# Ten of nineteen pipeline turns written as a register loop instead of straight-line code

## The chip, the cores and the metric

The kernel runs on one core of a Trainium2 chip. The metric is the device time in microseconds (us) of one execution. A core has five engines that run side by side, each with its own instruction stream: TensorE (PE in the rows; PEld are its weight loads), VectorE (DVE), ScalarE (ACT), GpSimd (POOL) and SyncE (SP), which here only issues DMA transfers. An engine has a sequencer, which reads the stream, handles waits, jumps and register operations itself and passes the rest on; rows of a sequencer have a q behind the engine's name (PEldq, DVEq). The engines meet only through semaphores.

## The reference

Four blocks are applied one after the other to x of shape (16, 256, 256), all conditioned on a vector for each of the 16 batches:

```python
def A0(x):   # L0: an adapter whose weights are generated from the condition
    down = relu(einsum('bld,bnd->bln', x, Wd + dWd) + bd)
    return x + einsum('bln,bdn->bld', down, Wu + dWu) + bu
def A1(x):   # L1: a layer norm with a gate
    return ((x - mean) * rsqrt(var + eps) * w + b + tar_bias) * w + b
def L2(x):   # attention (16 heads of 16) and a gelu MLP of width 1024
    q, k, v = split(h(x) @ Wqkv.T + bqkv)
    x = x + (softmax(q @ k.T / 4) @ v @ Wo.T + bo) * a1
    return x + (gelu(h2(x) @ Wf1.T + bf1) @ Wf2.T + bf2) * a2
def L3(x):   # gated MLP of width 1024, its product rounded to 8 bits for each row
    val, gate = split((x * scale * rsqrt(ms + eps)) @ up_w.T)
    return act_quant(val * gelu(gate)) @ weight_quant(down_w).T + x
```

Here h and h2 are layer norms with a scale and shift from the condition, and dWd and dWu are products of the condition with large matrices.

## The kernel before

A preparation (to about 75 us) generates the adapter weights of all batches; it has a small loop on TensorE, VectorE, ScalarE and the DMA queue (L549, L1025, L794, L384). Then the batches go through four stages: A (L0, L1, the q, k, v products), B (attention), C (its output projection and the first MLP) and D (the gated MLP). The stages form a pipeline over batches: in turn t, batch t is in A, t - 1 in B, t - 2 in C and t - 3 in D. There are 16 + 3 = 19 turns, t = 0 to 18.

Within a turn each engine works through a list written by hand, `ORDERS`. It names slices of the stages, for TensorE of a full turn `A.down B.s0 C.proj B.s1 A.up D.u0 ... B.t7 B.o2 D.y1 B.o3 C.xt`, and for VectorE `B.s0 C.proj B.s1 C.ln A.up D.u0 ... C.g3 D.y1 A.cur B.o3`. The lists of turns 0, 1, 2, 16, 17 and 18 are their own (`OWN_ORDER`), those of turns 3 to 15 are the list "full". Each slice waits for semaphores by count: `at(steps, name, b)` is the count that a semaphore has once step `name` of batch `b` is done, `b * len(steps) + index + 1`. With `b` a Python number that is a constant in the instruction; the code also takes `b` as a register expression. `past(...)` is the wait for the same step some batches earlier, before a buffer is used again. Buffers that alternate between turns are picked by `par`, the turn's parity, a Python number.

The slices of which the text speaks, where one turn ends and the next begins:

- `B.s0` to `B.s7` (L634): scores of one pair of heads, which VectorE reduces to maxima (nmax, L1128). `B.o0` to `B.o3` (L669): probabilities times v.
- VectorE's `B.o3`: transpose, reciprocal, product, transpose back into oT (L1152, L1154, L1160, L1164).
- `C.proj` (L680): TensorE multiplies oT with Wo; it waits for that last transpose. VectorE scales the result with a row of tC (xc, L1174).
- `D.y1` (L753, then ys on VectorE, L1220): last product of stage D. `C.xt` (L717): transposes of x3, the input of D. `A.down` (L577): first product of the next batch; it needs `cur` (L1047), its weights.

`turns` emits an engine's program. `body` is the engine's function `turn(t, par, slices)`; `before` puts the late weight preparation into turns 0 to 2.

Of the kernel before, what the change touches and what calls it, by code (L numbers as in the profile page):

```python
# [13 lines left out]
NB = 16  # L14
# [50 lines left out]
def at(steps, name, b):  # L65
# [5 lines left out]
ORDERS = {  # L71
  "full": {
    "SP": """
        C.tc A.load B.m0 A.qs B.m1 A.ks D.y0 A.ql A.kl D.y1""".split(),
    "PE": """
        A.down B.s0 C.proj B.s1 A.up D.u0 B.s2 D.u1 C.ht D.u2 B.s3 C.f0 B.m0 C.f1 B.s4 C.f2 A.ht C.f3 B.s5 D.u3 B.t0 B.s6 A.q B.s7 D.qt0 B.t1 A.k D.y0 B.m1 B.t2 B.o0 A.v B.t3 C.g0 B.t4 C.g1 B.t5 B.o1 C.g2 B.t6 D.qt1 C.g3 B.t7 B.o2 D.y1 B.o3 C.xt""".split(),
    "ACT": """
        A.down D.u0 C.lnb D.u1 C.ht D.u2 C.f0 A.lnb C.f1 C.f2 A.ht C.f3 D.u3 B.t0 A.q D.qt0 B.t1 A.k B.t2 A.v B.t3 B.t4 B.t5 B.t6 D.qt1 B.t7 C.xt""".split(),
    "DVE": """
# [82 lines left out]
def order(slices, a, b, c, d):  # L162


    on = {"A": a, "B": b, "C": c, "D": d}
    out = []
    for name in slices:
        what = name[2:].rstrip("0123456789")
        if on[name[0]]:
            out.append((name[0], what, int(name[2 + len(what):] or 0)))  # L170
    return out


def cond_seq_kernel(nc, xT, x, hyper, base, cols, k64, rows, w_qkv, w_o, w_f1, w_f2, w_up, w_down, out,
                    rows_scratch, cur_scratch, qk_scratch):
    ctx = ExitStack()
    with ctx:
# [155 lines left out]
        def turns(eng, body, engine, before={}):  # L333

            def alone(t):
                slices = order(ORDERS[OWN_ORDER.get(t, "full")][engine], t < NB, 1 <= t <= NB, 2 <= t <= NB + 1, t >= 3)
                if (t, None) in before:
                    before[t, None]()
                first = 0
                for k, one in enumerate(slices):  # L340
                    if (t, one) in before:
                        body(t, t % 2, slices[first:k])
                        before[t, one]()
                        first = k
                body(t, t % 2, slices[first:])

            for t in range(NB + 3):
                alone(t)

        def past(eng, sem_, steps, name, b, back):  # L350
# [6 lines left out]
        def _(sp):  # L357
# [81 lines left out]
            def turn(t, par, slices):  # L439
# [7 lines left out]
                for stage, what, n in slices:  # L447
# [41 lines left out]
                    elif (stage, what) == ("D", "y"):  # L489
                        sp.wait_ge(dve_d, at(DVE_D, f"y{n}", t - 3))  # L490
                        sp.dma_start(out[bass.ds(stored, 1), n * P:(n + 1) * P, :].rearrange("o p n -> (o p) n"), ys[:, n, :]).then_inc(y_out[n], 16)

            turns(sp, turn, "SP", {(1, None): late_weights})
            for r in range(RT):
                sp.wait_ge(y_out[r], 16 * NB)
# [3 lines left out]
        def _(pe):  # L499
# [68 lines left out]
            def turn(t, par, slices):  # L568
# [187 lines left out]
                for stage, what, n in slices:  # L756
# [8 lines left out]
                    elif stage == "D" and what in ("u", "qt", "y"):  # L765
                        {"u": d_u, "qt": d_qt, "y": d_y}[what](n)

            turns(pe, turn, "PE", {(0, ("A", "q", 0)): with_qkv, (2, None): with_f1, (3, None): with_up})


        @block.scalar
        def _(act):
# [36 lines left out]
            def turn(t, par, slices):  # L809
# [107 lines left out]
                for stage, what, n in slices:  # L917
# [24 lines left out]
                    elif stage == "D":  # L942
                        if what == "u":
                            d_u(n)
                        elif what == "qt":
                            d_qt(n)

            turns(act, turn, "ACT", {(0, ("A", "lnb", 0)): qkv_weights, (1, None): late_weights})


# [503 lines left out]
```

## Time and profile before

| | |
|---|---|
| median of 3 runs | 962.45 us (958.84 to 966.71) |
| the profiled execution | 966.71 us |
| its span, first to last instruction | 964.9 us |
| outside the span | 1.8 us |
| TensorE busy | 864.0 us |
| VectorE, ScalarE, GpSimd busy | 554.0, 512.3, 242.5 us |
| granted TensorE clock, mean of the span | 0.93 |

The span lies within the execution's time, the median is of executions without a fixed relation to the profiled one. Register operations, waits, jumps and the issuing of DMAs do not count as busy. A granted clock of 1.00 is TensorE's full 2.4 GHz, 0.50 is 1.2 GHz.

### The profile page before, as it was taken

What the parts mean: (1) busy time and instruction counts of PE and PEld (TensorE: products, weight loads), DVE (VectorE), ACT (ScalarE), POOL (GpSimd) and SP (SyncE); (2) the same over time, 40 slices, a digit from 0 to 9 for tenths busy, and PEclk for the clock granted to TensorE, in tenths of its full rate; (3) what the DMA queues carried; (4) which work ended last, traced back from release to release, by engine and by line L of the source; (5) the groups of instructions that cost most, each with busy time, mean ns of one, the idle gap of its engine ahead of it and who ended that gap; (6) DMA issues with size and microseconds to landing.
All of it is one profiled execution on the core that took longest, in us unless ns stands there. A gap on an engine that the chain in (4) does not pass through costs nothing.

```text
span 964.9 us, 15818 instructions
## 1 busy us (share of the span) xinstructions
PE 864.0 (90%) x5852; PEld 638.1 (66%) x5852; DVE 554.0 (57%) x1063; ACT 512.3 (53%) x796; POOL 242.5 (25%) x333
## 2 busy tenths in 40 slices
PE   7644375989999999999999999999999999989987
PEld 4103254758786868787777777777777777857675
DVE  1213467467575757575758485857576666655424
ACT  0102442537474757565656666565656575736551
POOL 3003102142322323140505040505050504120210
PEclk9755676889999999999999999999999999999998
DMA  9986861522525161616152625151524243240000
GB/s 349 362 341 223 206 170 23 145 49 78 126 73 132 57 148 45 159 46 152 53 141 64 137 67 137 53 145 47 143 52 145 54 138 67 80 82 2 29 12 12
DMA packets 53068, 109.56 MB, mean 114 GB/s; under 512 B 5280, under 2 KB 14880, under 8 KB 50288
## 3 DMA queue, kind: packets, MB, share of 16 engines
q1 hardware_dynamic: 52992, 108.56, 40.0%
q8 instruction: 46, 0.75, 0.3%
q14 instruction: 30, 0.25, 0.1%
HBM read 74.38 MB, written 33.64 MB: 112 GB/s over the span
## 4 chain that ended last, share of the span: by engine, by line
PE 73%; DVE 8%; issue 7%; DMA 6%; POOL 3%; ACT 1%; SPq 1%; POOLq 0%; DVEq 0%; ACTq 0%
PE bank L503 28%; PE bank L708 12%; PE pair_t L655 5%; PE pair_t L503 5%; PE pair_s L634 5%; PE pair_s L669 4%; DMA hyp<-in_hyper 3%; PE bank L680 3%; PE bank L753 3%; DVE nmax L1128 2%; PE bank L583 2%; PE bank L745 2%; DMA Kp<-qk_scratch 1%; DVE cur L1047 1%; DVE oq L1152 1%
## 5 line engine op out<-in xcount | busy, mean ns | idle before, releaser
L1128 DVE TENSOR_REDUCE nmax<-pair_s 128x4 f32<-128x1024 f32 x128 | 156.2, 1220 | 77.8 <-PE pair_s L634 76.9
L863 ACT ACTIVATE Pr<-pair_t 128x1024 f32<-128x1024 f32 x128 | 131.1, 1024 | 103.7 <-PE pair_t L655 103.5
L708 PE MATMUL bank<-wf,G 128*128 128x256 f32 x512 | 126.1, 390 | 0.0
L503 PE MATMUL bank<-wup_hi,hD_hi 128*128 128x512 f32 x256 | 110.7, 433 | 3.8 <-POOL hD_lo L1323 3.2
L1351 POOL TENSOR_TENSOR x<-x,xcr 128x512 f32<-128x512 f32 x16 | 20.4, 1277 | 355.4 <-DVE x L1186 355.4
L708 PEld LDWEIGHTS bank<-wf,G 128*128 128x128 f32 x512 | 92.3, 190 | 20.0 <-issue 5.4
L503 PE MATMUL bank<-wup_hi,hD_lo 128*128 128x512 f32 x256 | 102.8, 402 | 0.0
L503 PE MATMUL bank<-wup_lo,hD_hi 128*128 128x512 f32 x256 | 102.5, 400 | 0.0
L907 ACT ACTIVATE gl<-bank,rsD 128x512 f32<-128x512 f32 x64 | 43.9, 686 | 79.2 <-PE bank L503 79.0
L634 PE MATMUL pair_s<-Kp,Qp 48*128 48x256 f32 x512 | 66.0, 338 | 16.6 <-DVE nmax L1128 10.4
L634 PEld LDWEIGHTS pair_s<-Kp,Qp 48*128 48x128 f32 x512 | 40.6, 195 | 46.8 <-issue 27.4
L669 PE MATMUL pair_s<-Pr,Va 128*32 128x256 f32 x1024 | 69.9, 392 | 1.2 <-ACT Pr L863 1.1
L1152 DVE STREAM_TRANSPOSE oq<-pair_s 128x512 f32<-128x512 f32 x32 | 22.9, 716 | 76.0 <-PE pair_s L669 76.0
L655 PE MATMUL pair_t<-Qp,Kp 50*128 50x256 f32 x512 | 64.5, 330 | 1.2 <-DMA Qp<-mt 0.9
L655 PEld LDWEIGHTS pair_t<-Qp,Kp 50*128 50x128 f32 x512 | 38.7, 187 | 35.8 <-issue 27.0
L503 PEld LDWEIGHTS bank<-wup_hi,hD_hi 128*128 128x128 f32 x256 | 49.4, 193 | 19.1 <-POOL hD_lo L1323 3.6
L1196 DVE SCALAR_TENSOR_TENSOR hd<-bank,rsD,gl 128x512 f32<-128x512 f32 x64 | 47.8, 747 | 24.4 <-PE bank L503 23.9
L503 PEld LDWEIGHTS bank<-wup_lo,hD_hi 128*128 128x128 f32 x256 | 49.1, 192 | 12.2
L503 PEld LDWEIGHTS bank<-wup_hi,hD_lo 128*128 128x128 f32 x256 | 49.5, 193 | 9.4
L503 PE MATMUL bank<-hA_hi,wqkv_hi 128*128 128x256 f32 x128 | 41.4, 323 | 3.2 <-POOL hA_lo L1323 3.2
L1323 POOL TENSOR_TENSOR hA_lo<-hA,hA_hi 128x512 fp32r<-128x512 f32 x16 | 20.6, 1288 | 88.5 <-ACT hA_hi L842 88.5
L669 PEld LDWEIGHTS pair_s<-Pr,Va 128*32 128x32 f32 x1024 | 27.2, 110 | 23.0 <-issue 4.1
(176 smaller groups left out, 1877.9 us busy)
## 6 DMA issues: line engine op xcount, KB each, us to landing
hyp<-in_hyper SPq DMA_DIRECT2D x16, 1024.0 KB, 10.6
Qp<-qk_scratch SPq DMA_DIRECT2D x32, 384.0 KB, 6.1
Kp<-qk_scratch SPq DMA_DIRECT2D x32, 384.0 KB, 9.0
qk_scratch<-q_hi SPq DMA_DIRECT2D x16, 512.0 KB, 2.8
qk_scratch<-k_hi SPq DMA_DIRECT2D x16, 512.0 KB, 2.8
tC<-rows_scratch SPq DMA_DIRECT2D x16, 384.0 KB, 3.7
cur_scratch<-gen SPq DMA_DIRECT2D x16, 256.0 KB, 10.4
xT_t<-in_xT SPq DMA_DIRECT2D x16, 256.0 KB, 4.1
```

The source lines that it names most:

```text
L503: mm = pe.matmul(dst, l, r, start=first and i == 0, stop=last and i == 2)
L634: mm = pe.matmul(pair_s[:, half, r * L:(r + 1) * L], Qp[lo:lo + KQ, 1 - par, p, r * P:(r + 1) * P], Kp[lo:lo + KQ, 1 - par, p, :], start=T ...
L655: mm = pe.matmul(pair_t[:, half, k * L:(k + 1) * L], Kp[lo:lo + KM, 1 - par, p, k * P:(k + 1) * P], Qp[lo:lo + KM, 1 - par, p, :], start=T ...
L669: mm = pe.matmul(bank[1][32 * j:32 * j + 32, (g % 2) * L:(g % 2 + 1) * L], Va[:, 1 - par, k, 4 * g + j, :], Pr[:, (2 * g + j // 2) % 4, j ...
L680: mm = pe.matmul(bank[5][:, r * D:(r + 1) * D], oT[:, k, r * P:(r + 1) * P], wo[:, k, :], start=k == 0, stop=k == KT - 1)
L708: mm = pe.matmul(bank[5][:, r * D:(r + 1) * D], G[:, k, r * P:(r + 1) * P], wf2[:, k, :], start=k == 0, stop=k == FT - 1)
L753: mm = pe.matmul(bank[6][:, 0:D], qT[:, k, :], wq3[:, k, :], start=k == 0, stop=k == FT - 1)
L863: act.activation(Pr[:, p % 4, :, :].rearrange("p a n -> p (a n)"), pair_t[:, :, :].rearrange("p a n -> p (a n)"), ACT.Exp, scale=DH ** -0. ...
L907: act.activation(gl[:, n % 2, :], bank[6][:, :], ACT.Gelu, scale=rsD[:, 1, n // 2:n // 2 + 1]).then_inc(act_d, 1)
L1128: dve.tensor_reduce(nmax[:, n % 2, :, p % GP, :], pair_s[:, :, :].rearrange("p a (r n) -> p a r n", r=RT), AX.X, ALU.max, negate=True).the ...
L1152: dve.transpose(oq[:, :, :, :].rearrange("p s b e -> p (s b e)"), bank[1][:, :]).then_inc(dve_o, 1)
L1196: dve.scalar_tensor_tensor(hd[:, (n % 2) * HALF:(n % 2 + 1) * HALF], bank[7][:, :], rsD[:, 1, n // 2:n // 2 + 1], gl[:, n % 2, :], ALU.mul ...
```

## The change

The turns 4 to 13 are no longer written out but stand in a loop of five passes, each of two turns, so that the parity stays a constant. The loop counter is a register of each engine, and what depends on the turn (the counts of the waits, the addresses of DMAs in HBM) is computed from it. Turns 0 to 3 and 14 to 18 stay as they were. There is no barrier in the loop; each engine jumps back by itself.

```diff
@@ -344,7 +344,13 @@
                         first = k
                 body(t, t % 2, slices[first:])
 
-            for t in range(NB + 3):
+            full = order(ORDERS["full"][engine], True, True, True, True)
+            for t in range(4):
+                alone(t)
+            with eng.Fori(4, NB - 2, 2) as t:
+                body(t, 0, full)
+                body(t + 1, 1, full)
+            for t in range(NB - 2, NB + 3):
                 alone(t)
 
         def past(eng, sem_, steps, name, b, back):
```

Lines below stand six lower in the changed kernel (L680 is L686 there). The instruction lists of both programs show what the diff does not. In them REGISTER_ALU is one register operation and ISA a fused one, which computes several values.

TensorE before, where any full turn ends and the next begins: the last `B.o3` products, `C.xt`, `A.down`, `B.s0`, `C.proj`.

```order
L669 MATMUL pair_s<-Pr,Va 32x256 x7
L717 MATMUL bank6<-small,x3 128x128 [waits dve_d,pool_c]
L717 MATMUL bank6<-small,x3 128x128 x3
L577 MATMUL bank4<-xT_t,cur 128x256 [waits act_a,cur_ready,xT_in]
L577 MATMUL bank4<-xT_t,cur 128x256
L634 MATMUL pair_s<-Kp,Qp 128x256 [waits dve_m,dve_o,kp_in,qp_in]
L634 MATMUL pair_s<-Kp,Qp 128x256 x3
L680 MATMUL bank5<-wo,oT 128x256 [waits dve_c,dve_o]
```

TensorE after, the end of a pass:

```order
L675 MATMUL pair_s<-Pr,Va 32x256 x7
L359 REGISTER_ALU [waits pool_c]
L723 MATMUL bank6<-small,x3 128x128 [waits dve_d]
L723 MATMUL bank6<-small,x3 128x128 x3
L350 REGISTER_ALU
L350 COMPARE_AND_BRANCH
```

TensorE after, the start of a pass, to which the jump goes:

```order
L350 ISA
L580 REGISTER_ALU [waits xT_in]
L359 ISA [waits cur_ready]
L583 MATMUL bank4<-xT_t,cur 128x256 [waits act_a]
L583 MATMUL bank4<-xT_t,cur 128x256
L628 ISA
L359 ISA [waits kp_in,qp_in]
L359 ISA [waits dve_m]
L640 MATMUL pair_s<-Kp,Qp 128x256 [waits dve_o]
L640 MATMUL pair_s<-Kp,Qp 128x256 x3
L680 REGISTER_ALU
L359 ISA [waits dve_o]
```

The matmuls keep their order; register operations stand between them, some of them carry a wait, and the counter's step and the jump stand after `C.xt`.

VectorE before, at the same place: `A.cur`, `B.o3`, then `B.s0` and `C.proj` of the next turn.

```order
L1047 SCALAR_TENSOR_TENSOR cur<-cur,base_c 128x512 [waits dve_w,cur_in]
L1152 STREAM_TRANSPOSE oq<-pair_s 128x512 [waits dve_o,pe_o]
L1154 RECIPROCAL rec<-oq 128x16 [waits dve_o]
L1160 TENSOR_TENSOR on<-oq,rec 128x2x8x16 [waits dve_o]
L1164 STREAM_TRANSPOSE oT<-on 128x256 [waits pe_c,dve_o]
L1128 TENSOR_REDUCE nmax<-pair_s 128x2x2 [waits dve_m,pe_s]
L1174 TENSOR_TENSOR xc<-bank5,tC 128x512 [waits pe_c,pool_c,tC_in]
```

VectorE after, the end of a pass:

```order
L1152 REGISTER_ALU
L1158 STREAM_TRANSPOSE oq<-pair_s 128x512 [waits dve_o,pe_o]
L1160 RECIPROCAL rec<-oq 128x16 [waits dve_o]
L1166 TENSOR_TENSOR on<-oq,rec 128x2x8x16 [waits dve_o]
L1170 STREAM_TRANSPOSE oT<-on 128x256 [waits pe_c,dve_o]
L350 REGISTER_ALU
L350 COMPARE_AND_BRANCH
```

VectorE after, the start of a pass:

```order
L350 ISA
L359 ISA [waits pe_s]
L1134 TENSOR_REDUCE nmax<-pair_s 128x2x2 [waits dve_m]
L1176 ISA
L1177 ISA [waits pe_c]
L359 ISA [waits tC_in]
L359 ISA [waits pe_c]
L1180 TENSOR_TENSOR xc<-bank5,tC 128x512 [waits pool_c]
```

Here the jump stands between the transpose that `C.proj` waits for and the first reduce of the next turn, and four fused operations stand before the scaling of the projection's result.

## Rows read from the trace of the kernel before

**Rows 1.** The page: busy us, share of the span and instructions of each engine.
```profile
PE 864.0 (90%) x5852; PEld 638.1 (66%) x5852; DVE 554.0 (57%) x1063; ACT 512.3 (53%) x796; POOL 242.5 (25%) x333
```

**Rows 2.** Two stretches: length, busy us by engine, clock, DMA; one turn, ten turns.
```profile
508.01:557.81 49.80, 49.49 (x355) 37.64 (x355) 32.70 (x65) 31.36 (x51) 14.42 (x20) 1.00 0.39 98
258.81:757.04 498.23, 495.17 (x3540) 376.30 (x3541) 326.80 (x641) 313.56 (x492) 144.21 (x200) 1.00 0.39 99
```

**Rows 3.** Whom TensorE waited for: us in total, times, longest.
```profile
PE bank L680 <- DVE oT L1164: 4.9, 15, 1.1
```

**Rows 4.** TensorE by time where turns 9 and 10 meet: start, us, what.
```profile
553.69 1.05 PE L753 MATMUL bank<-wq,qT 128*128 128x256 bf16 x8
...
555.67 0.66 PE L717 MATMUL bank<-small,x 128*128 128x128 f32 x4
...
557.81 1.99 PE L680 MATMUL bank<-wo,oT 128*128 128x256 f32 x8 [0.18 <-DVE oT L1164]
```

**Rows 5.** VectorE at the same place.
```profile
554.78 0.48 DVE L1220 SCALAR_TENSOR_TENSOR ys<-bank,am,x 128x256 f32<-128x256 f32 x1 [1.72 <-PE bank L753]
...
556.56 0.25 DVE L1154 RECIPROCAL rec<-oq 128x16 f32<-128x16 f32 x1
...
557.31 0.45 DVE L1164 STREAM_TRANSPOSE oT<-on 128x256 f32<-128x256 f32 x1
557.68 1.22 DVE L1128 TENSOR_REDUCE nmax<-pair_s 128x4 f32<-128x1024 f32 x1
559.84 0.69 DVE L1174 TENSOR_TENSOR xc<-bank,tC 128x512 f32<-128x512 f32 x1 [0.94 <-PE bank L680]
```

**Rows 6.** Lines of the small loops: sequencer instructions, ns min/median/max.
```profile
L549 PEldq FUSED_REGOPS  x3: 50/50/50, 24.5 to 50.3; - x3
L549 PEldq ALU_OP  x3: 36/36/42, 37.1 to 62.4; - x3
L549 PEldq COMPARE_BRANCH  x3: 76/213/231, 37.2 to 62.5; - x3
...
L1025 DVEq FUSED_REGOPS  x3: 51/51/51, 31.4 to 52.2; - x3
L1025 DVEq ALU_OP  x3: 40/40/40, 39.1 to 64.4; - x3
```

**Rows 7.** Separate waits near the joint: ns min/median/max, first and last start.
```profile
L353 PEldq EVENT_SEMAPHORE  x5: 51/51/481, 555.3 to 556.8; - x5
...
L1157 DVEq EVENT_SEMAPHORE  x1: 21/21/21, 556.6 to 556.6; - x1
...
L751 PEldq EVENT_SEMAPHORE  x1: 51/51/51, 552.7 to 552.7; - x1
```

**Rows 8.** Queue q8: whole span, 258.81 to 757.04, 544 to 545 us.
```profile
q8 instruction: 46, 0.75, 0.3%
...
q8 instruction: 29, 0.48, 0.4%
...
q8 instruction: 1, 0.02, 6.0%
```

**Rows 9.** DMA issues: what, how many, KB each, median us from issue to landing.
```profile
tC<-rows_scratch SPq DMA_DIRECT2D x16, 384.0 KB, 3.7
...
cur<-cur_scratch SPq DMA_DIRECT2D x32, 128.0 KB, 2.7
```

**Rows 10.** TensorE after long waits, by time; then stretches with its clock.
```profile
203.55 1.13 PE L577 MATMUL bank<-xT_t,cur 128*128 128x256 f32 x4 [2.95 <-DVE wq L1072]
...
206.11 3.78 PE L680 MATMUL bank<-wo,oT 128*128 128x256 f32 x8 [0.99 <-DVE oT L1164]
...
205.00:210.00 5.00, 4.01 (x12) 0.54 0.00 0
210.00:215.00 5.00, 5.00 (x20) 0.78 0.00 0
...
905.00:910.00 5.00, 4.41 (x19) 1.00 0.28 81
```

## Prediction

> **What bounds the kernel now.** I read the page first, for the shares of the engines [rows 1], then a table of stretches for the clock and the pace [rows 2]. TensorE is busy 864.0 of 964.9 us. From 258.81 us (the output projection of turn 4) to 757.04 us (that of turn 14), which are ten turns and just those that the change puts into a loop, it is busy 495.17 of 498.23 us at a granted clock of 1.00. A turn takes 49.8 us. So in this stretch the array sets the pace, VectorE (32.7 us a turn) and ScalarE (31.4 us) have room, and all idle time of TensorE together is 3.06 us. That is also the most that any gain here could give. In the list of waits [rows 3] only the projection waits for VectorE's transposed attention output with any regularity: 15 times, 4.9 us. The joint of two turns is the one tight place: the turn's last attention group ends, VectorE normalises and transposes it, and the projection of the next turn starts 0.18 us late [rows 4, 5].
>
> **The work itself does not change.** The loop issues the same matmuls, activations and vector operations in the same order, on the same buffers, with the same DMAs; no transfer gets larger and none moves. Added are two things: instructions that compute the values of the waits, and four jumps back (turns 4 to 13 are five passes).
>
> **Term 1, the register instructions.** Counted in the instruction lists of the changed program, the loop body of two turns holds on TensorE 55 single and 27 fused register operations, on VectorE 95 and 41, and nearly as many on ScalarE (78 and 39), which has as much room. The trace shows what one costs, in the small loops of the preparation [rows 6]: on TensorE 50 ns fused and 36 ns single, on VectorE 51 and 40. So a turn gets on TensorE (27 x 50 + 55 x 36) / 2 = 1.7 us and on VectorE (41 x 51 + 95 x 40) / 2 = 2.9 us. Some separate waits disappear in exchange (51 ns each on TensorE, 21 on VectorE [rows 7]). What of this lies on the path? The rows of the sequencers tell how far ahead of their engines they work. TensorE's sequencer handles the wait before the second output matmul (L751) at 552.7 us, and that group starts at 553.69 [rows 4, 7]: it is 1.0 us ahead while no wait holds it. At the joint its first L353 row starts at 555.3, when ys is done at 554.78 + 0.48 = 555.26 [rows 5, 7], and the transposes of x3 start at 555.67: there it is held by a semaphore and is only 0.37 us ahead. VectorE's sequencer handles the wait at L1157 at 556.6, when the reciprocal before it has just started (556.56): it is about one instruction ahead. So register work is covered by the operations in flight (on TensorE groups of 0.5 to 2 us, on VectorE operations of 0.25 to 1.2 us) except where it stands behind a wait that has only just been met. At the joint these are one fused operation ahead of the projection on TensorE (50 ns) and three fused ones behind the met wait ahead of VectorE's scaling of its result (3 x 51 ns = 0.15 us). I take 0.2 us a turn, 2.0 us for ten turns. Bounds: 0 (all covered), and all of TensorE's own 1.7 us less the waits that disappear (12 a turn before by the lists, 51 ns each): 1.7 - 0.6 = 1.1 us a turn, 11 us.
>
> **Term 2, the four jumps back.** The jump itself costs little: TensorE's compare-and-branch took 213 ns in the median of three [rows 6]. What is behind it may cost more. The profile shows instructions arriving by DMA: 46 packets, 0.75 MB, on the queue q8 [rows 8], which is 16 KB a packet; TensorE executed 2 x 5852 instructions, 254 for each packet, so q8 is TensorE's. In the loop's stretch 29 of them come in 498 us, one in 17.2 us. So the instructions are streamed, and the loop body is larger than a few packets: ten turns execute 3540 matmuls and as many weight loads, so two turns 1416 instructions [rows 2], and with the register operations and waits about 1510, six packets. The preparation's loops do not answer whether the start of such a body is still there at the jump: the longest, TensorE's, is some 70 instructions. I choose that it is not, because the rows show one page fetched for each page passed, all along, which is how a buffer behaves that is refilled in order; but in straight-line code no page is needed twice, so this is a choice, and the other is the first rival.
>
> The price of one refetch has no row. Nearest: an instruction packet is busy for 6.0% of 16 engines' microsecond, 0.96 us [rows 8]; loads that VectorE waits for land 2.7 us after issue (cur) and 3.7 us (tC) [rows 9]. I take the 2.7 us, the shorter of the two. At the end of a pass TensorE's sequencer reaches the jump with 0.37 us of work in flight, jumps (0.2 us) and waits 2.7 us: the array stands for 2.7 + 0.2 - 0.37 = 2.5 us. VectorE reaches its own jump after the transpose issued at 557.31 [rows 5] and could go on at 557.31 + 0.2 + 2.7 = 560.2 instead of 557.68, 2.5 us late; the score matmuls that it then reduces are 2.5 us late themselves, so this runs beside TensorE's. The same holds for ScalarE, for GpSimd, and for the queue, whose load of tC VectorE reads at 559.84 [rows 5]: it is issued after the queue's own jump and so late by about as much as its reader. Nothing is counted twice, then: 4 x 2.5 = 10.0 us. Bounds: 0.2 us a jump, and 3.7 + 0.2 - 0.37 = 3.5 us.
>
> A page of the Trainium skill speaks on this: "Runtime: NRT & Kernel Launch", section "Instruction fetch mechanics", says that instruction memory is refilled in order in 16 KiB blocks and that a taken branch whose target is outside the current window has to fetch its page before execution goes on. By that rule every one of the four jumps misses. The 16 KB packets of q8 agree with it; the miss itself no run here shows yet.
>
> **The sum.** Before: 966.71 us for the profiled execution, 964.9 us of it the span. After: 966.71 + 2.0 + 10.0 = 978.7 us. The profiled execution was the slowest of three, 4.3 us above their median of 962.45 us, so against the median I predict 974.5 us. Changes within 1% (9.6 us) are about what a measurement of this kernel cannot tell from none: its three runs lie 8 us apart.
>
> **Rivals.**
> 1. The body stays in the instruction memory, and the jumps are nearly free: 4 x (0.21 + 0.05) + 2.0 = 3.0 us, 965.5 us. For it: nothing in the profile shows the memory's size, and the engines other than TensorE have short bodies (97 instructions on GpSimd, 88 on the queue, the lists say), which might fit. Against it: the orderly refilling. The same page of the skill gives TensorE 128 KiB, 2048 instructions; a body of about 1510 would fit if old pages were kept. This is the case that ends as "no change"; 0.27.
> 2. The refetch also costs the clock. Before 205 us TensorE waited 2.95 us for VectorE, and the clock fell: 0.54 in the next 5 us and 0.78 in the 5 us after, and the projection took 3.78 us instead of 1.99 [rows 10, 4]. That is 5 x 0.46 + 5 x 0.22 = 3.4 us. With TensorE busy 4.41 of 5 us (905 to 910) it stayed at 1.00 [rows 10]. A gap of 2.5 us lies between; if the fetch takes 3.7 us, the gap is 3.5 us and the clock falls: 4 x (3.5 + 3.4) + 2 = 29.6 us, 992 us. 0.23.
> 3. The register instructions are not covered, 11 us instead of 2, with the refetch of the forecast: 983.5 us. Against it speaks the lead of 1.0 us. 0.08.
> 4. It gets faster: the program is shorter, and q8 brings 24 or so packets instead of 46, each of which keeps one of the 16 engines for 0.96 us from the loads of Qp and Kp. But all that TensorE waits for in the loop's stretch, loads included, is 3.06 us [rows 2], so this gives at most that: 960 us, still within 1%. 0.04.
>
> **How the numbers follow.** The forecast has 0.38, with a range of its own of 966 to 981 us (terms 0 to 4 us and 0.8 to 14 us). About two thirds of it lie beyond 1% (972.1 us): 0.25. Slower is that, the second rival and the third, 0.23 + 0.08: 0.56. Faster by over 1% has no mechanism and gets 0.02. The rest is the same, 0.42. The range of 8 in 10 takes in the first rival and reaches to the second: 962 to 993 us.
>
> **What would show it.** In the profile after: four gaps of 2 to 3 us before the first matmuls of a pass (turns 6, 8, 10, 12), and none at the joint inside the body; the reduce of VectorE after the jump equally late; about as many packets on q8 as before (46), since each pass fetches its pages again. If q8 shows only some 24 (46 less four passes of 5.6), the body stayed. A granted clock under 1.00 behind the gaps is the second rival. Turns inside a pass of 50.0 us instead of 49.8 are term 1, and of 51 us the third rival. Wrong would make it above all the refetch: its chance to be none, or to take longer than any load that the trace shows.

## The result and the profile after

| | before | after |
|---|---|---|
| median of 4 runs each | 962.1 us | 988.0 us (987.26 to 989.79) |
| span of the profiled execution | 964.9 us | 985.4 us |
| ten turns, projection of turn 4 to that of turn 14 | 498.23 us | 522.93 us (256.00 to 778.93) |

The change makes the kernel slower by 2.7%: ratio 1.0268, 95% interval 1.0224 to 1.0314. In the profiled executions the ten turns of the loop are longer by 24.7 us, while the spans differ by 20.5 us: the stretches outside the loop were 4.2 us shorter, and the profiled execution of the kernel before was the slowest of its four. So nearly all of the 25.9 us between the medians lies in the loop. Forecast were 974.5 us.

The pages' lines of engines and of the instruction queues, against [rows 1, 8]: TensorE has the same matmuls, and q8, its instruction queue, brings 23 packets instead of 46.

```profile
PE 868.3 (88%) x5852; PEld 641.3 (65%) x5852; DVE 556.0 (56%) x1063; ACT 505.8 (51%) x796; POOL 240.4 (24%) x333
...
q8 instruction: 23, 0.38, 0.2%
q14 instruction: 37, 0.30, 0.1%
```

Stretches from one output projection to the next, as in [rows 2] (length, busy us by engine, clock). The first and third hold a jump, the second and fourth are the joint inside the body:

```profile
357.73:413.41 55.68, 52.40 (x354) 39.74 (x354) 32.82 (x64) 30.59 (x50) 14.22 (x20) 0.94 0.34 88
413.41:464.02 50.61, 49.65 (x354) 37.72 (x355) 32.94 (x64) 30.86 (x50) 14.24 (x20) 1.00 0.39 97
464.02:517.46 53.44, 49.69 (x354) 37.72 (x355) 32.94 (x64) 30.58 (x50) 14.20 (x20) 1.00 0.38 92
517.46:568.03 50.57, 49.58 (x354) 37.70 (x355) 32.93 (x64) 30.86 (x50) 14.23 (x20) 1.00 0.40 96
```

So two things were added. A turn without a jump takes 50.6 us, 0.8 more than the 49.8 of before; the four turns with one take 55.7, 53.4, 55.0 and 54.8 us. Ten times 0.8 us and some 16.5 us at the four jumps make up the 24.7, but for rounding. In the first, third and fourth of these turns the mean clock is 0.94, 0.97 and 0.97, in the second it stays at 1.00.

VectorE at the first jump, in order of time, answers to [rows 5]. The transpose for the projection is on time, the first reduce of the new pass is not, and nothing that the profile shows releases it ("issue"):

```profile
357.14 0.45 DVE L1170 STREAM_TRANSPOSE oT<-on 128x256 f32<-128x256 f32 x1
361.18 1.22 DVE L1134 TENSOR_REDUCE nmax<-pair_s 128x4 f32<-128x1024 f32 x1 [3.60 <-issue]
```

TensorE there, against [rows 4]: it passed its own jump at 355.3 us without a gap, starts the projection 0.29 us late (0.18 before), and then stands for that reduce. At the four jumps it stands 2.74, 2.82, 2.78 and 2.67 us. Behind the first the clock is at 0.50, behind the second, the longest of the four, it stays at 1.00 (second fence, two stretches of 5 us).

```profile
355.38 0.66 PE L723 MATMUL bank<-small,x 128*128 128x128 f32 x4
355.88 1.13 PE L583 MATMUL bank<-xT_t,cur 128*128 128x256 f32 x4
356.93 0.51 PE L640 MATMUL pair_s<-Kp,Qp 48*128 48x256 f32 x4
357.73 1.99 PE L686 MATMUL bank<-wo,oT 128*128 128x256 f32 x8 [0.29 <-DVE oT L1170]
362.46 0.80 PE L640 MATMUL pair_s<-Kp,Qp 48*128 48x256 f32 x4 [2.74 <-DVE nmax L1134]
```

```profile
362.00:367.00 5.00, 4.54 (x13) 3.57 (x14) 4.33 (x10) 0.00 (x0) 3.58 (x6) 0.50 0.01 2
468.00:473.00 5.00, 4.17 (x20) 3.24 (x20) 4.38 (x9) 1.01 (x1) 3.29 (x5) 1.00 0.00 0
```

The jump instructions themselves are short, as [rows 6] had it (ns min/median/max; first fence). The second fence has the engines' sequencers at the first jump alone, and the instruction packets of a whole pass (357 to 460 us). ScalarE goes on 0.2 us after its jump. VectorE's jump runs at 357.2 us and its next instruction at 360.9: its sequencer itself stands, behind the jump and ahead of the reduce. In between, at 359.1 us, q14 brings the first of the five packets of the pass; the second comes at 361.5.

```profile
L350 PEldq COMPARE_BRANCH  x5: 76/208/209, 355.3 to 776.6; - x5
...
L350 DVEq COMPARE_BRANCH  x5: 55/63/74, 357.2 to 778.5; - x5
```

```profile
L350 DVEq COMPARE_BRANCH  x1: 74/74/74, 357.2 to 357.2; - x1
L350 ACTq COMPARE_BRANCH  x1: 45/45/45, 357.3 to 357.3; - x1
L350 ACTq FUSED_REGOPS  x1: 56/56/56, 357.5 to 357.5; - x1
...
L350 DVEq FUSED_REGOPS  x1: 81/81/81, 360.9 to 360.9; - x1
...
q14 instruction: 5, 0.04, 0.1%
```

TensorE's waits for others in the whole execution (us in total, times, longest), against [rows 3]. The wait for the reduce was 10.4 us in 9 times in the kernel before, that for GpSimd's hC_lo 1.1 us in one; the wait for ScalarE's gl is new. (gl is the gelu's result in stage D, hC_lo a part of the input of the MLP's first product in stage C.)

```profile
PE pair_s L640 <- DVE nmax L1134: 21.9, 13, 2.8
...
PE bank L686 <- DVE oT L1170: 4.5, 13, 1.1
...
PE bank L509 <- ACT gl L913: 4.2, 9, 0.7
...
PE bank L509 <- POOL hC_lo L1329: 3.6, 11, 0.9
```

### The profile page after: what moved, and what is told of

Same layout as the page of the kernel before. It is cut to its first block, busy times and chain, and to the rows that moved or that the text cites. A ratio compares the mean times of both kernels' runs of the same rounds, so it can differ in the third digit from the quotient of the medians.

```text
span 985.4 us, 17558 instructions
## 1 busy us (share of the span) xinstructions
PE 868.3 (88%) x5852; PEld 641.3 (65%) x5852; DVE 556.0 (56%) x1063; ACT 505.8 (51%) x796; POOL 240.4 (24%) x333
## 4 chain that ended last, share of the span: by engine, by line
PE 68%; issue 9%; DVE 7%; DMA 6%; POOL 4%; ACT 4%; SPq 1%; ACTq 0%; DVEq 0%; POOLq 0%
PE bank L509 25%; PE bank L714 12%; PE pair_t L661 5%; PE pair_s L675 4%; PE pair_t L509 4%; PE pair_s L640 4%; PE bank L759 3%; DMA hyp<-in_hyper 3%; PE bank L686 2%; PE bank L589 2%; PE bank L751 2%; POOL hC_lo L1329 2%; DVE nmax L1134 1%; DMA Kp<-qk_scratch 1%; DVE cur L1053 1%
## 5 line engine op out<-in xcount | busy, mean ns | idle before, releaser
L509 PEld LDWEIGHTS bank<-wup_lo,hD_hi 128*128 128x128 f32 x256 | 49.9, 195 | 12.3
L509 PEld LDWEIGHTS bank<-wup_hi,hD_lo 128*128 128x128 f32 x256 | 50.3, 196 | 9.6
L509 PE MATMUL bank<-hC_hi,wf_hi 128*128 128x256 f32 x128 | 39.3, 307 | 3.6 <-POOL hC_lo L1329 3.6
```

The costliest lines, as they stand in the source:

```text
L509: mm = pe.matmul(dst, l, r, start=first and i == 0, stop=last and i == 2)
```

## The experiments

The semaphore counts are the same numbers whether an engine computes them or carries them as constants, so the loop can be given to any engine alone. Each ratio is to the kernel before, run beside the experiment on the same chip; it read 961.0 to 962.9 us there. The turns are those of the profiled execution; a single number is their median. q8 and q14 are instruction packets: q8 serves TensorE, q14 the other engines, as the loop of each shows. ScalarE padded and TensorE with 4 turns a pass have two runs each, the others four or more.

| kernel | median us | ratio to before (95%) | turn, no jump | turns with a jump | q8 | q14 |
|---|---|---|---|---|---|---|
| before | 962.1 | 1 | 49.8 | | 46 | 30 |
| the change | 988.0 | 1.0268 (1.0224 to 1.0314) | 50.6 | 53.4 to 55.7 | 23 | 37 |
| VectorE alone | 978.1 | 1.0165 (1.0134 to 1.0197) | 50.3 | 52.1 to 53.9 | 46 | 44 |
| ScalarE alone | 967.8 | 1.0058 (1.0034 to 1.0081) | 50.4 | 50.3 | 46 | 26 |
| TensorE alone | 963.1 | 1.0005 (0.9990 to 1.0021) | 49.9 | 49.8 | 24 | 30 |
| all but VectorE | 970.5 | 1.0073 (1.0045 to 1.0101) | 50.4 | 50.4 | 23 | 23 |
| ScalarE alone, wait last | 967.1 | 1.0064 (1.0042 to 1.0085) | 49.8 | 49.8 | 46 | 25 |
| VectorE's jump moved | 972.1 | 1.0113 (1.0083 to 1.0142) | 50.7 | 50.7 | 23 | 17 |
| ScalarE alone, padded | 981.6 | 1.0218 (1.0183 to 1.0253) | 51.9 | 51.9 | 46 | 26 |
| TensorE alone, 4 turns a pass | 975.3 | 1.0152 (1.0117 to 1.0188) | 49.8 | 53.0 and 54.5; the turns behind them 51.4 and 51.2 | 50 | 30 |
| VectorE alone, 40 places later | 968.3 | 1.0072 (1.0045 to 1.0100) | 50.3 | 50.6 | 46 | 25 |
| VectorE alone, 128 places later | 988.0 | 1.0272 (1.0225 to 1.0318) | 50.3 | 53.8 to 53.9 | 46 | 45 |
| all, shifted, ScalarE's wait last | 973.1 | 1.0115 (1.0078 to 1.0153) | 50.4 | 50.6 | 23 | 17 |
| the same, VectorE's waits last too | 971.8 | 1.0092 (1.0061 to 1.0124) | 50.3 to 51.4 | 50.6 to 50.9 | 23 | 17 |

**Which engine.** One edit, with other names in the tuple:

```diff
+            if engine not in ("DVE",):
+                for t in range(NB + 3):
+                    alone(t)
+                return
```

> Only VectorE runs turns 4 to 13 as the loop; the other engines keep straight-line code. Theory V (VectorE's jump back stalls its stream 3.6 us, as in the gap before its first reduce of a pass, and TensorE waits for that reduce): four gaps of about 2.8 us on TensorE, the clock low behind some of them, 4 x 4 = 16 us over before plus a little for the register operations, so about 978 us. Theory R (the loss is the register operations in the streams, spread over all turns, and a jump matters on any engine): under 4 us over before, about 965 us.

> Only ScalarE runs the loop. In the changed stream its table loads stand behind instructions that carry waits. Theory T (a table load of 1.28 us that no longer runs ahead of its wait makes ScalarE late): 0.7 us in each of the ten turns, 7 to 8 us over before, about 970 us, no gap after a jump. Rival: ScalarE has room and the 0.7 to 1.0 us a turn inside a pass come from TensorE's own register operations: 0 to 1 us over before, 962 us.

> Only TensorE runs the loop. If its body stays in instruction memory and its register operations are covered, it is as before, 962 us, 0 to 2 us over, and the queue q8 brings 23 packets instead of 46. The rival to theory T expects 7 to 10 us over before here, about 971 us.

> All engines but VectorE run the loop. Theory V: the four gaps are gone, what is left is 0.7 to 0.8 us in each of ten turns, 970 us. Rival (any engine's jump stalls the joint, VectorE's only ended last): still gaps of 2 us or more after the jumps, 978 us or more.

VectorE alone costs 15.2 us, ScalarE alone 4.8, all but VectorE 7.5; TensorE alone costs 0.1, which is nothing beside its interval. Theory V holds: without VectorE's loop there is no gap, with it alone there are four. Its total of 978 us was met by parts that were not the expected ones. TensorE stands 2.1 to 2.2 us and not 2.8, and the clock falls at the first jump only, so that the four jumps cost 9.3 us and not 16. But VectorE alone also costs 0.5 us in each turn without a jump, more than theory V allowed. Why its stream stands 2.9 us here and 3.6 us in the change was not tested. ScalarE alone costs less than the 7 to 8 us that theory T expected; TensorE alone and all but VectorE came out about 1 us or less above the expected 962 and 970 us. VectorE's stop in its own trace at the first jump:

```profile
360.50 1.23 DVE L1138 TENSOR_REDUCE nmax<-pair_s 128x4 f32<-128x1024 f32 x1 [2.95 <-issue]
```

**The table loads.** In ScalarE's loop the waits whose counts are in registers stand on instructions of their own, and a table load is placed right ahead of the activation, so behind them. In a turn of the changed kernel the load starts only when TensorE has finished the products that the gelu reads, and TensorE then waits 0.48 us for the gelu. With ScalarE alone in the loop it waits for gl in each of the ten turns, 4.5 us in all, which is the 0.5 us a turn. In the change:

```profile
418.55 1.28 ACT L913 ACT_TABLE_LOAD   x1 [4.59 <-PE bank L509]
419.85 0.69 ACT L913 ACTIVATE gl<-bank,rsD 128x512 f32<-128x512 f32 x1
```

The experiment writes the wait for TensorE as the last one, so that the activation carries it. Here is the edit of `C.f`; those of `B.t` and of `D.u`, whose gelu the rows show, are alike:

```diff
-                    act.wait_ge(pe_c, at(PE_C, f"f{n}", c))
                     past(act, pe_c, PE_C, "y", c, 1)
+                    act.wait_ge(pe_c, at(PE_C, f"f{n}", c))
```

> Only ScalarE runs the loop, as in the run before that took 967.8 us, and in three slices (D.u, C.f, B.t) the wait for TensorE is written last, so that it is carried by the activation itself and the table load of 1.28 us stands ahead of it. Theory T (the loss is the table load behind the wait): TensorE's wait for gl goes from 4.5 us to 0, the turns fall from 50.3 to 49.8 us, 963 us. Rival (ScalarE's loss is its register operations, which stay): 50.3 us a turn, 968 us.

The load now runs while ScalarE waits, TensorE waits for gl in none of the ten turns, and each of them takes 49.8 us again:

```profile
456.60 1.28 ACT L917 ACT_TABLE_LOAD   x1
460.81 0.69 ACT L917 ACTIVATE gl<-bank,rsD 128x512 f32<-128x512 f32 x1 [2.93 <-PE bank L513]
```

In the loop, theory T is shown. The whole kernel is no faster for it, 967.1 us and not the 963 expected. The edit also reached the straight-line turns, and there it does the opposite: in turn 14 the load ran while ScalarE waited before (first line) and stands behind the wait now (second line).

```profile
757.49 1.28 ACT L907 ACT_TABLE_LOAD   x1
...
759.80 1.28 ACT L917 ACT_TABLE_LOAD   x1 [4.31 <-PE bank L513]
```

Turns 14 and 15 went from 49.8 to 50.15 us, and TensorE waits 0.6 us for gl in the two, where it did not before. The profiled execution (965.0 us) was the fastest of five; what else the median holds was not traced.

**VectorE's jump at another place, and the size of a body.**

```diff
+            k = full.index(("B", "o", 1)) if engine == "DVE" else 0
...
+            body(4, 0, full[:k])
             with eng.Fori(4, NB - 2, 2) as t:
-                body(t, 0, full)
+                body(t, 0, full[k:])
                 body(t + 1, 1, full)
+                body(t + 2, 0, full[:k])
+            if k:
+                body(NB - 2, 0, full[k:])
...
```

> All engines in the loop as in the change, but VectorE's pass begins and ends ahead of B.o1, where it waited 4.7 us for TensorE in the kernel before. Theory V (VectorE refetches after its jump, 3.6 us): the refetch stays but is hidden, no gap of 2.7 us at the joint, the clock stays up, about 50.6 us for each turn, 971 us. Rival (the gap comes from the joint itself, for instance from the register operations that all engines do there): still 4 x 4 us, 985 us or more.

The time is close to the expected one, 972.1 against 971 us, but not for the expected reason. q14 brought 17 packets, fewer than in any kernel so far, so there was no refetch to hide, although the body is as long (305 instructions). The test says nothing on hiding, and raised the question what decides a miss. The size was tried on ScalarE, with 80 waits in `D.qt0` of every turn of the loop (which become 40 instructions), and on TensorE with `Fori(4, NB, 4)` and four calls of `body`:

> Only ScalarE runs the loop, and its body is made longer with waits that are long met, from 233 to 313 instructions; VectorE's body, which misses, has 300. If size decides whether a body stays in instruction memory: q14 brings more packets than the 26 of the run without them (at least 3 more for each of four jumps, 38 or more), and ScalarE stands for some 3.6 us after its jump, which it has room for in part: A.up waits, 970 to 980 us. If it is something particular to VectorE: 26 or 27 packets, 968 to 970 us.

> Only TensorE runs the loop, with four turns a pass (turns 4 to 15 in three passes, two jumps) and so some 3100 instructions instead of 1510. If TensorE's memory keeps a body of 1510 but not one of 3100: q8 brings all 46 packets or so again, not the 19 or so that the shorter program has, and TensorE stands for 2.5 to 4 us after each of two jumps, once more with the clock: 6 to 14 us over before, 969 to 977 us. If a jump back never misses on TensorE: no gap, 963 us.

ScalarE's 313 instructions stay: 26 packets, as with 233, and no jump shows. The time, 981.6 us, lies above both expectations. The turns are 1.6 us longer, with and without a jump; the 40 waits took from 439.2 to 442.3 us in the turn looked at, which makes them the likely cause. TensorE's body of four turns does not stay: 50 packets, and the array stands 3.2 and 3.5 us at the two jumps. The clock falls behind both, to 0.66 and 0.60 in stretches of 5 us that start with the projection (459 and 664 us). Behind the second, 7 of the projection's 8 matmuls take 3.20 us, against 8 in 1.99 us.

```profile
q8 instruction: 50, 0.82, 0.4%
```

```profile
662.40 2.07 PE L587 MATMUL bank<-xT_t,cur 128*128 128x256 f32 x4 [3.49 <-issue]
664.40 0.80 PE L644 MATMUL pair_s<-Kp,Qp 48*128 48x256 f32 x4
665.12 3.20 PE L690 MATMUL bank<-wo,oT 128*128 128x256 f32 x7
```

**The place of a body.** VectorE's loop unchanged, with waits that are long met ahead of turn 0 (80 calls give 40 instructions, 256 give 128):

```diff
+            if engine == "DVE":
+                for _ in range(80):
+                    eng.wait_ge(prep, len(PREP))
```

> Only VectorE runs the loop, as in the run that took 978.1 us, with 40 waits that are long met put ahead of its first turn, so that the body of 300 instructions stands 40 places later. Theory P (the body's place against pages of 128 instructions, 8 KB as q14's packets, decides: four pages or three): it now fits, no refetch, q14 brings 44 less 19 packets, about 25, the joints lose no 1.9 to 3.5 us, 966 to 967 us (0.5 us a turn stay, and 0.8 us for the added waits). Theory S (the body is simply too long, or its refetch is VectorE's own): 978 us or more, 44 packets.

> The same with 128 waits ahead, a whole page of 128 instructions, so that the body has the place within its pages that it had without them. Theory P: the misses are back, some 44 packets, 978 to 981 us. Rival (more instructions ahead of the loop end the misses whatever their number): 967 to 970 us.

The packets and the gaps are as theory P has them: with 40 instructions ahead the misses are gone, with 128 they are back, at all four jumps. The times, 968.3 and 988.0 us, lie above the expected 967 and 981. The queue q14 of the one and the other, then VectorE's reduce behind the first jump in each:

```profile
q14 instruction: 25, 0.20, 0.1%
```

```profile
357.51 1.23 DVE L1141 TENSOR_REDUCE nmax<-pair_s 128x4 f32<-128x1024 f32 x1 [0.24 <-issue]
```

```profile
q14 instruction: 45, 0.37, 0.1%
```

```profile
366.77 1.22 DVE L1141 TENSOR_REDUCE nmax<-pair_s 128x4 f32<-128x1024 f32 x1 [3.01 <-issue]
```

The kernel with 128 costs 9.9 us more than VectorE alone without any shift. It has the lower clock behind all four gaps (turns of 53.8 to 53.9 us), where that one had it behind one (53.9, then three of 52.1 to 52.2), which is 4.8 us. The rest lies ahead of the loop: the projection of turn 4 starts at 262.9 us instead of 256.7.

The times of the packets also say where the pages end. In a pass of the change they come at 359.1 and 361.5 us, at the jump, and then at 366.8, 414.7 and 459.8 us, when VectorE's stream is at its instructions 325, 453 and 583 or so, counted from the start: 128 apart. They are VectorE's: in the last two kernels of the table, where its body is kept as well, q14 brings none from 337 to 764 us. (An instruction has 64 bytes by the packets of q8, 16 KB for 254, so 8 KB are 128.) With ends at about 325, 453, 582 and 710, the body of 299 to 598 touches four pages, and so does that of 427 to 726; those of 339 to 638 and, with the jump moved, of 378 to 682 touch three. The two with four pages missed and the two with three did not. The five packets of a pass are the four pages and the one behind them.

**All of it together**, once with ScalarE's waits last within the loop, once with the waits of VectorE's `D.u`, `B.s` and `C.proj` last as well:

```diff
-                    dve.wait_ge(pe_s, at(PE_S, f"s{p}", b))
                     n = p // GP
                     if p % GP == 0:
                         past(dve, dve_m, DVE_M, f"lo{n}", b, 1)
+                    dve.wait_ge(pe_s, at(PE_S, f"s{p}", b))
```

> All engines in the loop as in the change; VectorE's body stands 40 places later, and within the loop ScalarE's three slices wait for TensorE last. Theories P and T together: no gaps at the joints and no 0.5 us a turn from the table loads, VectorE's 0.4 to 0.5 us a turn stays: 966 to 968 us, 22 us less than the change. If something else were at work in the full loop, 975 us or more.

> As the last one, and VectorE's slices D.u, B.s and C.proj within the loop also wait for TensorE last, so that their register operations stand ahead of the wait that is met last. If VectorE's 0.5 us a turn is register operations behind a wait that has just been met: turns of 49.9 to 50.0 us and 963 to 964 us, level with the kernel before. If it is their number: as the last one, 967 us.

The four gaps are gone and 15 to 16 us of the 26 with them. But both kernels are some 5 us or more slower than expected. The ten turns take 50.5 us in the mean and not 50.3, which is 2 us of it; TensorE's waits for hC_lo (4.0 us in the whole execution) and for VectorE's hd, the gated product in stage D (3.0 us), remain. Putting VectorE's waits last did not help: the interval of the one overlaps that of the other, and the wait for hd grew to 5.0 us. Both stay slower than the kernel before, ratios 1.0115 and 1.0092.

## Why the prediction was wrong

- **What bounds the kernel, and that the work does not change: right.** TensorE sets the pace, the joint of the turns is the tight place, and all executed matmuls and activations are the same in number.
- **Term 2, that the body is not kept: wrong for the engine on which the sum stood, right for one that it ran beside.** TensorE's body stayed (24 packets on q8 instead of the 46 that the forecast expected, and 0.1 us with the loop on TensorE alone), which was the first rival. VectorE's body of 300 instructions did not, though it is a fifth as long, and so the gap came behind the projection, at the wait for VectorE's reduce, and not before the first matmuls of a pass. The prediction asked for one answer for all engines and looked for it in the size and in TensorE's packets. The step that failed is "I choose that it is not", made once for five engines and priced on TensorE; what stood at the jumps was VectorE's stream.
- **The price of a refetch: too low.** Taken were 2.7 us; VectorE's stream stood 3.5 to 3.7 us in the change, 2.8 to 3.0 us alone, and TensorE's at four turns a pass 3.2 and 3.5 us. The load of tC, 3.7 us [rows 9], was the nearer row. That the exposed part, 2.7 to 2.8 us on TensorE, came out near the 2.5 us of the forecast is luck: a longer stop on another engine, of which the two microseconds of the projection cover a part, took the place of a shorter one with little cover.
- **The clock: a rival that came true in part.** The forecast put the clock at nothing for its gap of 2.5 us. Gaps of 2.7 to 2.8 us brought the clock down at three of four jumps of the change. The loss there is the difference of like turns: 55.7, 55.0 and 54.8 us against 53.4 us, 1.4 to 2.2 us each, 5.2 us in all; the 3.4 us of the second rival were too much.
- **Term 1: forecast 0.2 us a turn, measured 0.8.** That TensorE's own register operations are covered was right: TensorE alone costs next to nothing. It overlooked ScalarE's table load of 1.28 us, which the register-valued waits push behind the wait: 0.5 us a turn, gone when the wait was put last. For that the instruction list of ScalarE had to be read, and the prediction had read those of TensorE and VectorE and given ScalarE "as much room". VectorE's 0.5 us a turn is measured, its cause is open. With 40 instructions ahead of its loop TensorE waits over the ten turns 1.4 us for hd, 1.3 us for parts (L1149) and 0.8 us more than before for oT, so its operations come later; the order of the waits in three of its slices made it no better.
- **The sum.** 2.0 + 10.0 us were forecast; some 8 us over ten turns and 16.5 us at four jumps came, of which 5.2 are the clock's and 11.3 the stops. Each term was too small, and the range (to 993 us) held the time only because the clock's rival had drawn it out.

## What to carry to other kernels

The jumps of a register loop cost next to nothing where an engine's body stays in its instruction memory, and some 3 us of that engine's stream each where it does not. Ask this for each engine by itself, count its instruction packets, and if it misses, try the body some tens of instructions later before anything else. Waits whose counts are in registers become instructions of their own, and this can cost something even where the body stays (0.5 us a turn each on ScalarE and VectorE, nothing to speak of on TensorE): read the list for what now stands behind them, a table load above all. Within the loop it helped to write the wait that is met last as the last one; in straight-line code the same edit moved the load behind the wait. The price of a short stop is not only its length: behind stops of 2.1 to 2.8 us the clock fell in some places and not in others, and the length did not decide it.

## What the runs showed of the hardware

- A body of 300 instructions on VectorE was fetched anew at each jump when it began at place 299 or 427 of its stream, and kept when it began at 339; one of 305 at 378 was kept. By the page ends that the packets show, 128 instructions (8 KB) apart, the first two touch four pages and the others three. ScalarE kept 233 and 313 instructions at place 194. That four pages are too many and three are not is shown for these four bodies of VectorE only. TensorE kept a body of two turns and not one of four.
- The Trainium skill, in "Runtime: NRT & Kernel Launch", section "Instruction fetch mechanics", has a taken branch fetch its page unless it is in a window of two pages, of 16 KiB each. VectorE's misses agree with it in kind, though what came in one piece was 8 KB there. TensorE's runs disagree: its body of six packets of 16 KB was kept over four jumps, and here the measurement decides.
- At a miss the whole body comes again: VectorE alone brought 44 packets on q14 with misses and 25 without, 19 more for four jumps, close to the five of each pass in the change.
- A taken jump took 208 ns on TensorE and 45 to 74 ns on the others, and an engine whose body was kept went on at once (ScalarE 0.2 us after its jump); TensorE alone in the loop lost 0.1 us in all with four of them.
- TensorE's clock after stops of 2.1 to 2.8 us: it fell behind 2.67, 2.74 and 2.78 us and not behind 2.82 us in the change, behind 2.19 us and not behind 2.07 to 2.13 us with VectorE alone, and behind all four, 2.10 to 2.24 us, with 128 instructions ahead.
